# Row 14's parked sums are copied earlier, late groups rotate over four banks, and ScalarE issues the stores

## The diff under test

Row 14's part leaves bank 0 ahead of the turned states of rows 12 and 11, where it came behind them. The groups behind row 15 take the banks of rows 13 and 14 and banks 3 and 4 in turn, and each waits for the fold of the group that last held its bank. The 16 stores of x are issued by ScalarE where GpSimd issued them.

```diff
-GROUP_BANKS = (3, 4)
+LATE_GROUP = sum(len(GROUPS_AFTER[b]) for b in range(HEAD, LAST))
+LATE_BANKS = (BANK_DOWN[LAST - 2], BANK_DOWN[LAST - 1], 3, 4)
+
+def group_bank(n):
+    return 3 + n % 2 if n < LATE_GROUP else LATE_BANKS[(n - LATE_GROUP) % 4]
+
+def group_waited_for(n):
+    return max((m for m in range(n) if group_bank(m) == group_bank(n)), default=None)
...
# GpSimd's block
-            for b in ORDER[3]:
-                gp.wait_ge(h_ready, QUARTERS + rank(3, b) + 1)
-                gp.dma_start(x_out[:, b * FEATS:(b + 1) * FEATS], own(x, b)).then_inc(out_stored, 16)
-            gp.wait_ge(out_stored, 16 * ROWS)
...
# ScalarE's block
                     degree_root()
-                    for r in (14, 13, 12, 11):
-                        copy_hT(1, r)
+                    copy_hT(1, 14)
+                    copy_hT(1, 13)
                 if b > 0:
                     act.wait_ge(*diag_let_go(1, b - 1))
                     act.wait_ge(z_done, rank(0, b - 1) + 1)
                     copy_part(1, b - 1, (b - 1) % 2, 1)
+                if b == LAST:
+                    copy_hT(1, 12)
+                    copy_hT(1, 11)
...
             nc.scalar.copy(own_y(LAST, 0), half_of(BANK_DOWN[LAST], 0)).then_inc(last_copied, 1)
+            for b in ORDER[3]:
+                act.wait_ge(h_ready, QUARTERS + rank(3, b) + 1)
+                act.dma_start(x_out[:, b * FEATS:(b + 1) * FEATS], own(x, b)).then_inc(out_stored, 16)
+            act.wait_ge(out_stored, 16 * ROWS)
...
# TensorE's block
+            def await_group_bank(n):
+                before = group_waited_for(n)
+                if before is not None:
+                    pe.wait_ge(group_folded, before + 1)
+                elif n < LATE_GROUP:
+                    pe.wait_ge(part_copied, PARTS.index((3, 1)) + 1)
+                else:
+                    r = LAST - 2 + LATE_BANKS.index(group_bank(n))
+                    pe.wait_ge(*gathered(2, r))
+                    pe.wait_ge(part_copied, PARTS.index((3, r)) + 1)
...
# in the group loops of TensorE, and likewise in fold_group of VectorE
-                    if n < 2:
-                        pe.wait_ge(part_copied, PARTS.index((3, 1)) + 1)
-                    else:
-                        pe.wait_ge(group_folded, n - 1)
+                    await_group_bank(n)
...
-                        alone((4, r, g), 3, GROUP_BANKS[n % 2], GROUP_BANKS[n % 2], g == sources[0],
+                        alone((4, r, g), 3, group_bank(n), group_bank(n), g == sources[0],
```

More of the change, by code:

```diff
@@ L803, in _ @@
                     await_unit((4, r, g), 3)
-                    alone((4, r, g), 3, GROUP_BANKS[n % 2], GROUP_BANKS[n % 2], i == 0,
+                    alone((4, r, g), 3, group_bank(n), group_bank(n), i == 0,
                           g == sources[-1], g == sources[-1])
@@ L1003, in fold_group @@
                 dve.wait_ge(part_copied, PARTS.index((3, r)) + 1)
-                bank = GROUP_BANKS[n % 2]
+                bank = group_bank(n)
                 chain(nc.vector.tensor_tensor(own_y(r, 0), half_of(bank, 0), own_y(r, 0), ALU.add))
```

## The computation

```python
h = relu(layernorm(x)); x = x + adj @ (h * (u >= 0.1) / 0.9)                     # layer 0
h = relu(layernorm(x)); deg = clip(adj.sum(1) + 1, 1)                              # layer 1
z = relu(concat([h, (adj @ h + h) / deg]) @ W1 + b);  x = x + z / max(norm(z), 1e-12)
h = relu(layernorm(x)); a = adj + eye                                              # layer 2
x = x + (dinv[:, None] * a * dinv[None, :]) @ h @ W2   # dinv = a.sum(1) ** -0.5
h = relu(layernorm(x)); x = x + concat([h, adj @ h / (adj.sum(1) + 1)]) @ W3.T     # layer 3
```

## Baseline

| | before |
|---|---|
| median of 3 runs | 1945.23 us |
| profiled execution, its own time | 1944.17 us |
| its span | 1942.4 us |
| TensorE matmul busy | 1905.4 us, 98% |
| VectorE busy | 854.9 us, 44% |
| ScalarE busy | 115.1 us, 6% |
| GpSimd busy | 11.3 us, 1% |
| moved by DMA, mean rate | 670.30 MB, 345 GB/s |
| TensorE waits for a fold (L1006) | 4.0 us in 3 waits |
| granted TensorE clock | 0.999 |

### One profiled run, no edit

The page is one execution under the profiler, slowest core; times in us unless marked ns, Lnnn a source line. Parts: engine busy times, 40 slices in busy tenths (PEclk is TensorE's granted clock), DMA queues, the critical chain, the costliest instruction groups (busy, mean ns, idle before and its releaser), DMA issues.

```text
span 1942.4 us, 17859 instructions
## 1 busy us (share of the span) xinstructions
PE 1905.4 (98%) x7216; PEld 751.6 (39%) x7216; DVE 854.9 (44%) x1023; ACT 115.1 (6%) x293; POOL 11.3 (1%) x29
## 2 busy tenths in 40 slices
PE   5999999999999999999999999999999999999998
PEld 2333333333333333344444444344444444344333
DVE  8678999988877763622112111321211110110322
ACT  0000000000000001100000000111000000000000
POOL 0000000000000000000000000000000000000000
PEclk9999999999999999999999999999999999999999
DMA  9999999998888875498888888397999989999998
GB/s 383 421 421 421 421 420 421 421 415 349 344 320 315 309 290 215 170 372 291 293 298 287 300 297 287 150 400 287 399 382 368 347 304 422 376 360 415 353 422 337
DMA packets 93632, 670.30 MB, mean 345 GB/s; under 512 B 11120, under 2 KB 11120, under 8 KB 12656
## 3 DMA queue, kind: packets, MB, share of 16 engines
q1 hardware_dynamic: 92160, 666.94, 87.4%
q0 software_dynamic: 768, 2.10, 0.3%
q10 hardware_dynamic: 624, 0.13, 0.0%
HBM read 667.03 MB, written 2.10 MB: 344 GB/s over the span
## 4 chain that ended last, share of the span: by engine, by line
PE 90%; DVE 7%; DMA 2%; issue 1%; ACT 0%; SPq 0%; POOL 0%; DVEq 0%
PE acc L509 48%; PE acc L538 36%; PE Z L559 3%; PE DEG L569 1%; DMA ring<-stream_in 1%; PE DEG L577 1%; DMA diag<-stream_in 1%; DVE inverse L846 1%; DVE mean L842 1%; PE HT L600 1%; DVE states L886 0%; DVE z_sb L878 0%; DVE squares L845 0%; DVE centred L843 0%; ACT rooted L358 0%
## 5 line engine op out<-in xcount | busy, mean ns | idle before, releaser
L509 PE MATMUL acc<-ring,states 128*64 128x512 f32 x4160 | 919.5, 594 | 29.0 <-DMA ring<-stream_in 21.2
L538 PE MATMUL acc<-ring,states 128*128 128x512 f32 x1792 | 778.8, 594 | 0.0
L509 PEld LDWEIGHTS acc<-ring,states 128*64 128x64 f32 x4160 | 297.4, 137 | 605.2 <-issue 595.5
L538 PEld LDWEIGHTS acc<-ring,states 128*128 128x128 f32 x1792 | 337.3, 190 | 414.0 <-issue 414.0
L944 DVE TENSOR_TENSOR row_sum<-row_sum,ring 128x2048 f32<-128x2048 f32 x187 | 428.5, 2292 | 9.0 <-DMA ring<-stream_in 3.8
L878 DVE TENSOR_TENSOR z_sb<-Z,deg_rsqrt 128x256 f32<-128x256 f32 x16 | 6.8, 425 | 337.2 <-PE Z L559 337.1
L911 DVE TENSOR_TENSOR y<-acc,y 64x512 f32<-64x512 f32 x16 | 11.1, 691 | 282.3 <-PE acc L538 274.9
L509 PE MATMUL acc<-diag,states 128*64 128x512 f32 x448 | 103.6, 595 | 0.0
L374 ACT COPY y<-acc 64x512 f32<-64x512 f32 x45 | 26.1, 580 | 1023.1 <-PE acc L509 748.6
L559 PEld LDWEIGHTS Z<-below,y 128*128 128x128 f32 x512 | 62.9, 191 | 50.6 <-issue 15.0
L1005 DVE TENSOR_TENSOR y<-acc,y 64x512 f32<-64x512 f32 x36 | 24.6, 683 | 111.7 <-PE acc L509 111.4
(11 more groups left out here) (77 smaller groups left out, 374.3 us busy)
## 6 DMA issues: line engine op xcount, KB each, us to landing
ring<-stream_in SPq DMA_DIRECT2D x604, 1024.0 KB, 8.6
diag<-stream_in SPq DMA_DIRECT2D x28, 1024.0 KB, 10.4
x<-x_in SPq DMA_DIRECT2D x4, 512.0 KB, 7.2
y<-u_in SPq DMA_DIRECT2D x4, 512.0 KB, 9.1
x_out<-x POOLq DMA_DIRECT2D x16, 128.0 KB, 5.8
below<-w_in ACTq DMA_DIRECT2D x6, 16.0 KB, 6.2
bias<-b_in ACTq DMA_DIRECT2D x1, 32.0 KB, 10.9
```

Source lines behind the costliest of these rows:

```text
L509: return nc.tensor.matmul(half_of(bank, half), h[layer % 2][:, J], moving, start=start, stop=stop)
L538: done = nc.tensor.matmul(acc[bank][:, :], states[:, J * 2 * F:(J + 1) * 2 * F], source_tile(slot(key), k), start=first and k == 0, stop=l ...
```

## A guess before measuring

TensorE, busy for 98% of the span, was taken to bound the kernel, leaving only its few waits and the tail. 1945.2 less 1.4, 0.3 and 0.4 gave 1943.1 us, 8 times in 10 within 1940.9 to 1945.0.

## Measured

Run time stayed within half a per cent, down by 0.19%.

The changed kernel takes 1940.49 us, the median of 12 runs (1939.86 to 1943.14); the kernel before, on the same chip and measured in turn with it, takes 1944.7 us (1943.49 to 1946.34, 12 runs). The ratio is 0.9981 with a 95% interval of 0.9972 to 0.999: 4.2 us or 0.2% faster, and by the interval between 1.9 and 5.4 us. The profiled execution took 1941.59 us with a span of 1939.8 us, 2.6 us under the span of before. The ratio taken alone stands for 3.7 us.

A forecast was written before the change was run, and what follows sets the result against it.

The forecast's parts named there:

- Row 14's sums: Before the step at 766.41: TensorE's wait of 1.48 us goes, at most a tenth left, and is kept: minus 1.4 us.
- The four banks: Before 1818.89: the fold wait of 1.78 us goes, but only 0.3 us of fillable idle DMA time is gained.
- The last store: At the kernel's end: ScalarE can start it sooner than GpSimd, which issues it 0.32 us after its input: 0.4 us.
- The way to a slower end: Saturated stream: ScalarE's stores go as 1 KB packets, taking 12 us or more against 5.8: 1949.3 us; slower by over 0.2%: 0.05.

## Review

### Why the prediction was right in its direction and half as large as the gain

The kernel became 4.2 us faster (1944.7 to 1940.49 us, ratio 0.9981, interval 0.9972 to 0.999). The main cause is the two waits of TensorE that the change removes, 1.48 us for row 14's sums and 1.78 us for the fold of a late group: a kernel with both removed and GpSimd still storing was 3.1 us faster than the kernel before. The earlier copy of row 14's sums by itself gave 1.6 us, the four banks by themselves 1.35 us, the stores by themselves 0.9 us; the three add up to 3.9 us. Each of these is uncertain by about 1.7 us either way by its interval, so their sizes are read from the traces as well: 1.5 to 1.6 us, 0.3 to 1.0 us and 0.7 to 0.8 us. The traces of before and after differ by 2.6 us in all; the medians differ by 1.6 us more, because the profiled executions lie 0.5 us below and 1.1 us above their medians, and no trace shows where these 1.6 us are.

The late groups are those behind row 15; their start is the product with the weights that begins at 1812.42 in the kernel before.

- **The time.** The forecast was a gain of 2.1 us to 1943.1 us, most likely within 0.2%, with a range from 1940.9 us. The gain was twice that by the medians; the ratio 0.9981 is just within 0.2%. The median of 1940.49 us is 0.4 us below the range; the ratio applied to the 1945.23 us that the forecast started from gives 1941.5 us, inside it.
- **Row 14's sums (forecast 1.4 us): right.** The forecast was that the wait of 1.48 us at the seam of phases 1 and 2 goes and that the time is kept, because TensorE runs nearly without a gap for the next millisecond. With this part alone the kernel took 1942.75 us against 1944.34, and the trace of the whole change has TensorE starting the step at 764.88 where it was 766.41, and 1.6 us ahead at 1810.81. It is kept although the stream sets the pace of the last 100 us, since just ahead of that stretch the DMA engines were busy for only 0.35 of the time (61 GB/s in the 2 us from 1812.42): the loads waited for TensorE to free units and moved ahead with it.
- **The four banks (forecast 0.3 us): the term that was mis-sized.** The mechanism was right: the wait of 1.78 us for the fold goes, and the stream, which sets the pace of the last 100 us, takes part of it back. The traces show it in two ways. With full loads TensorE gained 2.0 us behind the late groups in each of three pairs of kernels that differ in the banks, and kept 0.28, 0.76 and 0.99 us of it at the last load. With the last quad's loads halved, which leaves out part of layer 3's sum, it kept all 2.0 us, and the time fell by 1.9 us (1940.95 to 1939.07). The reasoning behind the size was wrong, because the idle time of the DMA engines was taken as all that an earlier unit could fill, and a share of 1.00 as a full stream. Their share was 1.00 in the 6 us from 1822, but they moved 366 GB/s, and 427 with the four banks; counted by bytes, the 20 us from the start of the late groups moved 0.9, 0.4 and 1.0 us' worth more in the pairs that kept 0.76, 0.28 and 0.99 us. The idle share of these 20 us fell only from 0.08 to 0.07. So the traces give 0.7 us on average, with the forecast's 0.3 at their low end, and the times 1.35 and 1.5; what lies between is within their uncertainty, and it is left open.
- **The last store (forecast 0.4 us): too small by half.** The forecast took the issue gap of 0.32 us and a little more. The gap shrank to 0.03 us, the issuing instruction itself from 0.54 to 0.34 us, and what follows it by about 0.3 us: from the last x to the end it was 3.0 us with GpSimd and 2.2 us with ScalarE. The Trainium skill, in "DMA: Bandwidth & Descriptors", section "Latency and other measured facts", gives about 1 us to the first byte for a DMA issued by GpSimd and about 0.6 us for one issued by SyncE or ScalarE. The traces agree in the sign and nearly in the size: from the start of the last store's issue to the end of the span it was 2.7 us with GpSimd and 2.2 us with ScalarE, and the issue gap adds 0.3 us to that difference.
- **The way to a slower end (smaller packets that hold up the stream): half of it came.** The packets of the queue that ScalarE uses rose from 624 to 2928 with the stores, so they do go out as 128 rows of 1 KB each, plus 16 packets more (16 x 144 = 2304). The feared 12 us of the stream did not come: the queue's share of the engines' time was 0.3%, as it had been for GpSimd's. From the start of the late groups to the last load the whole change took 121.10 us against 121.12 us with GpSimd's stores; with the stores alone it was 122.09 against 121.38. So no price is shown, and one of up to 0.7 us is not excluded.

### What to carry to other kernels

Where a stream of loads is near its limit, read its bytes per second beside the busy share of the DMA engines: the room for an earlier load is what is missing from the full rate, also where the share says 1.00. A wait of the bounding engine ahead of a stretch that another resource sets is worth only what that resource was losing for it (here 0.3 to 1.0 of 2.0 us), and halving that resource's load shows the split directly in the traces (all 2.0 us arrived). The order of two independent copies on an engine that is 6% busy can cost the 98% busy engine its longest wait of a seam, so look at what stands ahead of the copy in its program, not at how busy its engine is.

### What the runs showed of the hardware that was not expected

- The DMA share stood at 1.00 while the rate was 366 GB/s for 6 us, just after TensorE's wait for a fold had delayed the freeing of buffers; without that wait it was 427 GB/s at a share of 1.02. The dip stands in all three traces with full loads and the wait, and in none of the three without it: in the 2 us that begin 12 us behind the start of the late groups it was 348, 344 and 328 GB/s against 426, 422 and 422, at shares of 0.97 to 1.01. Why the engines count as busy at the lower rate was not examined.
- A store of 128 KB behind the end of the stream ended 2.2 us after its data when ScalarE issued it (two traces) and 2.9 to 3.0 us when GpSimd did (six traces). With ScalarE the median store took 7.1 us to land in the busy stream and with GpSimd 5.8 us, and no instruction waited for these stores but the end of the kernel.
- The 16 stores were cut into 2304 packets with ScalarE and 768 with GpSimd, and took the same 0.3% of the DMA engines' time.
